# Weights of each stage loaded during earlier stages, vision weights combined in the patch tail, causal mask built from triangles

### What does this kernel compute?

```python
def reference(x, x_txt, ...):
    h = _L0_tok_ref(x, ...)                                   # patches, then 4 layers
    h = jnp.concatenate([h, _L0_txt_ref(x_txt, ...)], axis=1)
    h = h + _L0_attn_ref(_layernorm(h), Wq, Wk, Wv, Wo)       # 8 query heads, one key head
    h = h + _L0_ffn_ref(_layernorm(h), ...)                   # causal attention, 8 experts, top 2
    return h

# vision layer i
h = _ln(x, attn_ln_g[i], attn_ln_b[i])
q, k, v = jnp.split(h @ Wqkv[i], 3, axis=-1)                  # 4 heads of 64
a = jax.nn.softmax(jnp.einsum('bhqd,bhkd->bhqk', q, k) * scale, axis=-1)
x = x + jnp.einsum('bhqk,bhkd->bhqd', a, v) @ Wo[i] + bo[i]   # heads merged
h = _ln(x, ff_ln_g[i], ff_ln_b[i])
x = x + jax.nn.gelu(h @ W1[i] + b1[i], approximate=False) @ W2[i] + b2[i]
```

### What was edited?

Weights get classes of their own, with tiles that outlive one stage and a `load` that an earlier stage's SyncE program calls. Most lie at the right end of SBUF, so that they do not overlap the tiles of the stages in front. Vision weights of all four layers are loaded in the patch stage, and turned and combined there after the image loop; the vision layers are then unrolled in Python and use slices `[:, i]`. The text weights are loaded in the vision stage, Wv of joint attention in the text stage, the joint weights in its input stage, and all weights behind (output, causal, router, experts) in joint attention, after its first data loads. The clears of the vision stage move from VectorE to GpSimd. The vision output goes to a tile of its own, its stores are split at 16 rows, and their landing is awaited at the end of the text stage. The causal mask is no longer loaded as a whole: a 29 x 29 block per head is loaded and the rest is filled by memsets.

```diff
 # patch stage
+        m.vit_weights.load(sp, m.dram)
         sp.wait_ge(dve_w.sem, dve_w.at("x_clear"))
...
+        m.vit_weights.tensor(pe, ps, m.ident)
         phase_end(m, pe, ph)
...
-        act.wait_ge(dve_f.sem, dve_f.at("ss2"))
-        act.activation(tmp[:], var[:], ACT.Sqrt, bias=eps[:], scale=1.0 / DIM).then_inc(act_f.mark("std2"), 1)
+        def second_deviation():
+            act.wait_ge(dve_f.sem, dve_f.at("ss2"))
+            act.activation(tmp[:], var[:], ACT.Sqrt, bias=eps[:], scale=1.0 / DIM).then_inc(act_f.mark("std2"), 1)
+        m.vit_weights.scalar(act, ps, second_deviation)
 # VitWeights (15 loads of all layers; turn and combine as the loop did before)
+    def tensor(self, pe, ps, ident):
+        pe.wait_ge(self.landed, 16 * self.LOADS)
...
+        turn(0)
+        turn(1)
+        combine(0)
+        turn(2)
+        combine(1)
+        turn(3)
+        combine(2)
+        combine(3)
+    def scalar(self, act, ps, between):
...
+        copy_turned(0)
+        copy_turned(1)
+        between()
+        keep(0)
+        copy_turned(2)
+        keep(1)
+        copy_turned(3)
+        keep(2)
+        keep(3)
 # vision stage, SyncE
-        with sp.Fori(0, DEPTH) as i:
-            sp.wait_ge(dve_s.sem, dve_s.before("x_b2_1", i))
...
-            sp.dma_start(wqkv[:], m.dram["tok_Wqkv"][at].rearrange("l c n -> c (l n)")).then_inc(wts.sem, 16)
...
+        m.text_weights.load(sp)
         sp.wait_ge(dve_f.sem, dve_f.at("shift1"))
         for f in F2:
             for j in range(4):
-                sp.dma_start(m.dram["h_d"].rearrange("(g j t) c -> j t g c", j=4, t=T)[j, 0:NTOK, G * f:G * (f + 1)],
-                             xh[f][32 * j:32 * j + NTOK, :, 0]).then_inc(stored, 16)
-        sp.wait_ge(stored, 16 * 8)
+                dst = m.dram["h_d"].rearrange("(g j t) c -> j t g c", j=4, t=T)[j, 0:NTOK, G * f:G * (f + 1)]
+                for t0, t1 in ((0, 16), (16, NTOK)):
+                    sp.dma_start(dst[t0:t1], m.vit_out[f][32 * j + t0:32 * j + t1]).then_inc(m.vit_stored, 16)
 # vision stage, TensorE, ScalarE, VectorE
-        with pe.Fori(0, DEPTH) as i:
-            pe.wait_ge(wts.sem, wts.at(i))
...
+        for i in range(DEPTH):
...
-        for f in F2:
-            for z in (hT, tT, pr, pd, mixed, gl):
-                ins = dve.memset(z[f][:], 0.0)
-        ins.then_inc(dve_f.mark("clear"), 1)
 # vision stage, GpSimd
+        for f in F2:
+            for z in (hT, tT):
+                ins = pool.memset(z[f][:], 0.0)
+        ins.then_inc(pool_c.mark("turned"), 1)
+        for z in (pr, pd, mixed, gl):
+            for f in F2:
+                ins = pool.memset(z[f][:], 0.0)
+        ins.then_inc(pool_c.mark("rest"), 1)
 # ScalarE waits for "turned" before its first copies, ScalarE and VectorE for "rest" later in layer 0
 # text stage, SyncE
-        for dst, src in loads:
-            sp.dma_start(dst, src).then_inc(landed, 16)
...
+        m.joint_in_weights.load(sp)
...
+        sp.wait_ge(m.vit_stored, 16 * 16)
 # joint attention's input, SyncE (behind the loads of h)
+        m.joint_weights.load(sp)
 # joint attention, SyncE
-        for h in range(H):
-            sp.dma_start(wq[:, h // 4, h % 2, h // 2 % 2], m.dram["attn_Wq"][h * KD:(h + 1) * KD]).then_inc(wl, 16)
...
         for s in range(NBP):
             load_x(s, 0)
             load_v(s, 0)
+        m.joint_out_weights.load(sp)
+        m.causal_weights.load(sp)
+        m.causal_out_weights.load(sp)
+        m.expert_weights.load(sp)
         with sp.Fori(1, NP) as i:
 # causal stage, VectorE
+        dve.memset(mask[:], 0.0)
...
+        for a, k, w, o in WIDE:
+            for j in range(a, a + k):
+                if w > MB * (j + 1):
+                    dve.memset(mask[:, START[j] + MB * (j + 1):START[j] + w], MASKED)
...
         for a, k, w, o in WIDE:
-            ins = dve.tensor_copy(group(mask, a, k, w, o), mask32[:, a:a + k, 0:w])
+            for j in range(a, a + k):
+                ins = dve.tensor_copy(mask[:, START[j] + MB * j:START[j] + MB * j + MB], mask32[:])
```

More of the change, by code:

```diff
@@ new lines, with __init__, load @@
+class JointInWeights:
+    def __init__(self, nc, stack, whole, dram):
+        self.dram = dram
+        self.wv = stack.enter_context(nc.sbuf_tensor("ji_wv", [C, C], F32, side="right"))
+        self.landed = whole.enter_context(nc.semaphore("ji_landed"))
+    def load(self, sp):
+        sp.dma_start(self.wv[:], self.dram["attn_Wv"]).then_inc(self.landed, 16)
+class JointWeights:
+    H, KD, BU, KT, NBP = 8, 64, 4, T - 128, 4
+    LOADS = 9 + 6
+    def __init__(self, nc, stack, whole, dram):
+        sb = lambda n, s: stack.enter_context(nc.sbuf_tensor(n, s, F32, side="right"))
+        self.dram = dram
+        self.wq, self.wk = sb("jo_wq", [self.KD, 2, 2, 2, C]), sb("jo_wk", [self.KD, C])
+        D1 = self.KD + 1
+        self.v_tail = [sb(f"jo_v_tail{s}", [self.BU * self.KT, self.BU * D1]) for s in range(self.NBP)]
+        self.v_cross = [sb(f"jo_v_cross{k}", [self.BU * self.KT, self.BU * D1]) for k in range(self.NBP // 2)]
+        self.landed = whole.enter_context(nc.semaphore("jo_weights_landed"))
+    def load(self, sp):
+        for h in range(self.H):
+            sp.dma_start(self.wq[:, h // 4, h % 2, h // 2 % 2], self.dram["attn_Wq"][h * self.KD:(h + 1) * self.KD]).then_inc(self.landed, 16)
+        sp.dma_start(self.wk[:], self.dram["attn_Wk"]).then_inc(self.landed, 16)
+        for blocks in self.v_tail + self.v_cross:
+            sp.dma_start(blocks[:], self.dram["tail_blocks"]).then_inc(self.landed, 16)
@@ new lines, with __init__, load @@
+class JointOutWeights:
+    KT = 4
+    def __init__(self, nc, stack, whole, dram):
+        self.dram = dram
+        self.wo = stack.enter_context(nc.sbuf_tensor("po_wo", [C, 128, self.KT], F32, side="right"))
+        self.landed = whole.enter_context(nc.semaphore("po_weights_landed"))
+    def load(self, sp):
+        sp.dma_start(self.wo[:], self.dram["attn_Wo"].rearrange("o (p k) -> o p k", k=self.KT)).then_inc(self.landed, 16)
+class CausalWeights:
+    H, HD, KV, MB = 4, 16, 2, 29
+    LOADS = 14
+    def __init__(self, nc, stack, whole, dram):
+        sb = lambda n, s: stack.enter_context(nc.sbuf_tensor(n, s, F32, side="right"))
+        self.dram = dram
+        self.wq, self.wk, self.wv = sb("ca_wq", [self.H * self.HD, 2, C]), sb("ca_wk", [self.KV * self.HD, 2, C]), sb("ca_wv", [self.KV * self.HD, 2, C])
+        self.wo = sb("ca_wo_raw", [C, self.H * self.HD])
+        self.l1 = sb("ca_ln1", [2 * C, 1])
+        self.rope = [sb(f"ca_{n}", [128, 2 * T]) for n in ("cos", "cos_low", "sin", "sin_low")]
+        self.mask = sb("ca_mask32", [TM, self.MB])
+        self.landed = whole.enter_context(nc.semaphore("ca_weights_landed"))
+    def load(self, sp):
+        dram, HD, MB, landed = self.dram, self.HD, self.MB, self.landed
+        both = lambda w: w.unsqueeze(1).broadcast_to([w.shape[0], 2, C])
+        sp.dma_start(self.wq[:], both(dram["ffn_wq"])).then_inc(landed, 16)
+        sp.dma_start(self.wk[:], both(dram["ffn_wk"])).then_inc(landed, 16)
+        sp.dma_start(self.wv[:], both(dram["ffn_wv"])).then_inc(landed, 16)
+        for k in range(2):
+            sp.dma_start(self.l1[C * k:C * k + C], dram["ffn_ln1_w"].rearrange("(c o) -> c o", o=1)).then_inc(landed, 16)
+        sp.dma_start(self.wo[:], dram["ffn_wo"]).then_inc(landed, 16)
+        for k, name in enumerate(("rope_cos", "rope_sin")):
+            sp.dma_start(self.rope[2 * k][:], dram[name]).then_inc(landed, 16)
+            sp.dma_start(self.rope[2 * k + 1][HD:128], dram[name][0:128 - HD]).then_inc(landed, 16)
+        by_query = dram["causal_mask"].rearrange("p (j t) -> (p j) t", t=T).rearrange("(q r) t -> q r t", r=self.H)
+        for h in range(self.H):
+            sp.dma_start(self.mask[MB * h:MB * h + MB], by_query[0:MB, h, 0:MB]).then_inc(landed, 16)
@@ new lines, with __init__, load @@
+class CausalOutWeights:
+    NE = 8
+    LOADS = 3
+    def __init__(self, nc, stack, whole, dram):
+        sb = lambda n, s: stack.enter_context(nc.sbuf_tensor(n, s, F32, side="right"))
+        self.dram = dram
+        self.rw, self.l2, self.desc = sb("fo_router", [self.NE, C]), sb("fo_ln2", [C, 1]), sb("fo_desc", [TM, self.NE])
+        self.landed = whole.enter_context(nc.semaphore("fo_weights_landed"))
+    def load(self, sp):
+        sp.dma_start(self.rw[:], self.dram["ffn_router_w"]).then_inc(self.landed, 16)
+        sp.dma_start(self.l2[:], self.dram["ffn_ln2_w"].rearrange("(c o) -> c o", o=1)).then_inc(self.landed, 16)
+        sp.dma_start(self.desc[:], self.dram["descending"].partition_broadcast(TM)).then_inc(self.landed, 16)
@@ new lines, with __init__, load @@
+class ExpertWeights:
+    NE, HID, KF = 8, 170, 128
+    KT = HID - KF
+    LOADS = 8
+    def __init__(self, nc, stack, whole, dram):
+        sb = lambda n, s: stack.enter_context(nc.sbuf_tensor(n, s, F32, side="right"))
+        NE, KF, KT = self.NE, self.KF, self.KT
```

(91 more changed lines are left out.)

314 lines of the change are left out of this document (157 added, 157 removed).

### Where does the old version spend its time?

How to read it: one execution, slowest core, us unless ns; L and a number is a source line. 1 busy time by engine, 2 the same in 40 slices (tenths; PEclk the granted TensorE clock), 3 DMA queues, 4 the chain that set the end, 5 groups by cost and what they waited for, 6 DMA issues and landing times.

```text
span 2442.4 us, 38593 instructions
## 1 busy us (share of the span) xinstructions
PE 1781.0 (73%) x10700; PEld 1269.4 (52%) x10700; DVE 1228.4 (50%) x2358; ACT 829.8 (34%) x1797; POOL 312.6 (13%) x216
## 2 busy tenths in 40 slices
PE   6936666660546366999999997834888854899998
PEld 6935555540213234888888886413777743233332
DVE  4354353451346523566666563062888833555555
ACT  2203233230231112555555553131444421333333
POOL 0000000000000000000000000001444300755452
PEclk9998566665767656999999999965999955999999
DMA  6500000003000321111111113612000012754541
GB/s 119 103 12 1 7 0 6 6 0 99 0 0 0 76 64 46 48 51 49 49 49 49 50 49 101 216 45 50 20 19 19 10 22 54 141 121 98 122 100 38
DMA packets 162099, 128.96 MB, mean 53 GB/s; under 512 B 91952, under 2 KB 140524, under 8 KB 160556
## 3 DMA queue, kind: packets, MB, share of 16 engines
q1 hardware_dynamic: 162060, 128.50, 21.9%
HBM read 94.62 MB, written 33.56 MB: 52 GB/s over the span
## 4 chain that ended last, share of the span: by engine, by line
PE 62%; DVE 16%; issue 6%; DMA 6%; ACT 6%; SPq 4%; DVEq 0%; ACTq 0%; POOL 0%; POOLq 0%
PE banks L2382 8%; PE banks L1351 7%; PE banks L208 5%; PE banks L2395 4%; PE banks L1363 3%; PE banks L1377 3%; PE banks L1339 3%; PE banks L1804 3%; PE banks L1375 2%; PE banks L1573 2%; ACT jo_pr L1429 2%; PE banks L455 1%; DMA po_cx<-ctx_d 1%; PE banks L2110 1%; PE banks L1817 1%
## 5 line engine op out<-in xcount | busy, mean ns | idle before, releaser
L1471 DVE TENSOR_REDUCE jo_max<-banks 116x4 f32<-116x580 f32 x160 | 121.9, 762 | 199.1 <-PE banks L1351 199.1
L2514 POOL TENSOR_TENSOR ex_gz<-ex_z,ex_gate_rows 64x928 f32<-64x928 f32 x80 | 178.2, 2257 | 181.0 <-DMA ex_gate_rows<-gates_d 180.4
L2450 ACT ACTIVATE ex_silu<-banks 128x464 f32<-128x464 f32 (+2 forms) x220 | 122.5, 557 | 222.8 <-PE banks L2383 222.8
L1351 PE MATMUL banks<-jo_x,jo_q 128*116 128x290 f32 x640 | 194.9, 427 | 1.4 <-ACT jo_q L1420 0.9
L2033 POOL TENSOR_TENSOR ca_k<-ca_t 128x290 f32<-128x290 f32 x32 | 25.6, 801 | 1328.1 <-DVE ca_t L1970 1328.1
L2382 PE MATMUL banks<-ex_z,ex_wup 64*128 64x464 f32 x320 | 168.6, 608 | 7.3 <-issue 7.3
L2383 PE MATMUL banks<-ex_gz,ex_wup 64*128 64x464 f32 x320 | 168.7, 609 | 0.0
L1351 PEld LDWEIGHTS banks<-jo_x,jo_q 128*116 128x116 f32 x640 | 157.2, 279 | 9.6 <-issue 6.1
L1377 PEld LDWEIGHTS banks<-jo_v,jo_pt 128*116 128x116 f32 x1280 | 155.2, 182 | 12.8
L2491 DVE TENSOR_TENSOR ex_hid<-banks,ex_silu 128x464 f32<-128x464 f32 x160 | 101.5, 640 | 107.6 <-ACT ex_silu L2450 106.0
L1377 PE MATMUL banks<-jo_v,jo_pt 128*116 128x65 f32 x1280 | 149.2, 259 | 0.0
(11 more groups left out here) (436 smaller groups left out, 3557.3 us busy)
## 6 DMA issues: line engine op xcount, KB each, us to landing
po_cx<-ctx_d SPq DMA_DIRECT2D x64, 290.0 KB, 3.7
ex_gate_rows<-gates_d SPq DMA_DIRECT2D x20, 928.0 KB, 7.0
ctx_d<-jo_ctx SPq DMA_DIRECT2D x64, 280.0 KB
img<-in_x SPq DMA_DIRECT2D x96, 128.0 KB, 3.6
ex_gate_tail<-gates_d SPq DMA_DIRECT2D x160, 76.1 KB
jo_x<-xt_d SPq DMA_DIRECT2D x128, 36.2 KB, 2.0
ca_z<-zt_d SPq DMA_DIRECT2D x64, 72.5 KB, 2.2
ex_z<-zt_d SPq DMA_DIRECT2D x40, 116.0 KB, 2.6
```

Source lines behind the costliest of these rows:

```text
L1351: mm = pe.matmul(ps[0:TM, 2 * u + k, 0:2 * T], q[s][:].rearrange("c s h -> c (s h)")[:, j::NJ], xs[s][:].rearrange("p f s -> p (f s)"), st ...
L1471: dve.tensor_reduce(mx[u][:].rearrange("p (j r) -> p j r", r=2), scored, X, ALU.max).then_inc(dve_sc.mark(f"max{n}"), 1)
L2450: act.activation(silu[n % 3][0:k], ps[0:k, 2 * (n % 3), 0:N], ACT.Silu).then_inc(act_s.mark(f"s{n}"), 1)
L2514: pool.tensor_tensor(gz[s][low, 2 * k:2 * k + 2].rearrange("c e (j p) -> c e j p", j=JG), z[s][low].rearrange("c (j p) -> c j p", j=JG).un ...
```

### How long did it take before?

| what | value |
|---|---|
| time, median of 3 runs | 2434.9 us (2433.36 to 2435.6) |
| profiled execution, own time | 2444.19 us |
| its span | 2442.4 us |
| PE busy | 1781.0 us (73%) |
| DVE busy | 1228.4 us (50%) |
| ACT busy | 829.8 us (34%) |
| POOL busy | 312.6 us (13%) |
| chain that ended last, by engine | PE 62%, DVE 16%, issue 6%, DMA 6%, ACT 6%, SP's queue 4% |

### What was expected?

Nine stages run serially behind five-engine barriers, so whatever ends last at a border is paid in full. Savings of 42 - 2 + 13 + 33 + 10 + 20 + 3 + 8 + 2 = 129 us, less 4, gave 2310 us, range 2284 to 2342.

### Faster or slower?

Run time went down by 6.0%.

The changed kernel takes 2289.4 us (median of four runs, 2285.07 to 2296.89) against 2435.3 us for the kernel before beside it: a ratio of 0.9404, with a 95% interval of 0.9377 to 0.9431. The forecast was 2310 us. So the time fell by 146 us where 125 were forecast. The profiled execution's own time is 2296.89 us, its span 2295.0 us, 147.4 us shorter than the span before.

A forecast was written before the change was run, and what follows sets the result against it.

The forecast's parts named there:

- Vision layer borders: Between vision layers: waits for thirteen loads, then weight turning and combining, gone from three borders; about 14 us each, 42 gained.
- Clears: Vision stage's start: twelve clears, about 20 us, run on GpSimd beside normalisation; assumed 30 us there delays score copies; 13 gained.
- Combining in the patch tail: End of patch stage: combining vision weights there runs beside VectorE's normalisation; charged 2 us.
- Text: Text stage's start: with tokens resident, it starts when the vision stores are issued, not when tokens land; 33 us gained.
- Joint attention: Joint stage's start: last weight block no longer awaited, but the stage's own tile needs 3 us more; 10 us gained.
- Causal: Causal stage's start: first projection no longer waits for the mask landing at 1690.6, only clears done near 1670; 20 us gained.
- Router: Router's border: 3 us gained.
- Experts: Experts' border: last weight, landing at 2070.3 us, no longer awaited, and gates leave earlier; 8 us gained.
- Two small loads: Two small loads taken off the path: 2 us gained.
- Given back: Joint loop: 26 early loads stand ahead of its loads and stores in SyncE's queue, half a microsecond or more each; 4 us lost.
- both of the expectations written for it: Combining back in each layer: theory, about 6 us each over four layers, about 2310; rival, hidden, 2289 or up to 3 less.

### Why was the prediction right, and where its terms were off?

The main cause of the fall of 146 us is the one forecast: nine stages, and four layers in one of them, stood at their borders waiting for transfers and set-up that nothing else covered, and the change takes these off the path. In the trace before, TensorE stood 15.6 us for a layer's last weight and VectorE 31.2 us for the text stage's tokens; both waits are gone. Putting single parts back into the changed kernel returned, by the ratios of the times, 33 us for the text weights' loads, 21 for the vision clears on VectorE and 21 for the vision layers' loads. For the causal stage's loads and for combining in each layer the times alone give 8 us each, at the edge of what they separate; the trace gives 6.7 us and, at the end of the vision stage, 5.6. The rest is read from the traces alone and was not tried: the joint stage's start (11.5 us), the router's and experts' (5.4 together), the vision stores' issue and landing (7.4), and that the mask is smaller (12.9, by difference). Some 8 us are not of this cause: 5.2 inside the vision layers and 2.8 inside the text stage, where the same products took less time.

Term by term:

- **Vision layer borders, forecast 42 us: 43.2 measured over three layers, 38.0 of them at the borders.** The mechanism held: TensorE had idled 15.6 us for the layer's last weight and then turned and combined weights while both normalised halves were waiting. But no single one of the two things cost this. With only the loads put back the three borders took 21.7 us more, with only the combining put back 8.8; by difference 7.5 came of the one standing behind the other. That the sum fits so well is partly luck: 5.2 us lie inside the layers, which I had as unchanged. There the products of the probabilities with the activations, up to the output product, took 34.0 us in the first three layers together instead of 39.3; in layer 1 the granted clock was 0.85 over them, and 0.65 before.
- **Clears, forecast 13 us: 26.4 measured at layer 0. This is the step that failed most.** I assumed that GpSimd takes 30 us for the twelve clears and that the first score copies would wait for them. The clears took GpSimd 17.8 us, to 183.8 us, and the first score copies start at 190.5, so they held up none: GpSimd fills 128x2048 f32 in 1.80 us, VectorE in 1.76. On VectorE the clears had also lasted a little longer than I read: the last ended at 184.8 us, 21.3 after the first began. With the clears back on VectorE layer 0's first scores came 20.6 us later. The Trainium skill, "GPSIMD Engine Reference", section "Engine selection", has GpSimd about twice as slow as VectorE in elementwise work with two inputs and at roughly line rate with one. It gives nothing for a fill, which has no input; here the two engines fill alike. The other 5.7 us are a term that I left out: layer 0 too had combined its weights ahead of its scores, and I counted three borders where there are four starts. With combining back in the layers the stretch from vision's first VectorE instruction to layer 0's first scores took 26.15 us instead of 20.50.
- **Combining in the patch tail, forecast -2 us: -3.6 measured.** The barrier at the end of the patch stage waits for ScalarE's last copy of combined weights; with the combining taken out of the tail the vision stage began 3.5 us earlier.
- **Text, forecast 33 us: 38.7 measured.** With the text loads alone put back, 31.4 us returned between the vision stage's last addition and the text stage's first sum, so the loads' part, 31.7 of the 33, was right. What I had too small is the stores. That their landing is no longer awaited gave 3.3 us, where I had about 1.3; and I did not count their issue: from a tile of their own and split into 16 rows and 1, all sixteen are issued in 9.22 us, where eight of 17 rows had taken 13.28. Which of the two edits makes the issue shorter was not tried.
- **Joint attention, forecast 10 us: 11.5 measured.** As argued, the stage now starts with its own first tile, which lands at 822.1 us, and not with the last weight block.
- **Causal, forecast 20 us: 19.6 measured.** The size was right, and I did not say which half of the edit brings it: with the causal loads put back at the stage's start 6.7 us returned, so the small mask is, by difference, 12.9.
- **Router, forecast 3 us: 3.0 measured.** From the causal stage's last products to the output's squares 8.05 us passed before and 5.08 now. Counted from the causal stage's first scores it is 3.8, since 0.9 us lies in that stage's loop.
- **Experts, forecast 8 us: 2.4 measured. The step was wrong.** I took the last weight's landing (2070.3 us) for what the stage waited for. The chain is another: the gates are turned, stored, and read back as rows; GpSimd multiplies the tokens by them; then the first product. Before, the gates' store was issued 5.2 us after their turning began, behind eight weight loads in SyncE's queue; now 2.0 us after. These 3.2 us are all that the early loads can give, and the rest of the way from the store's issue to the product is 14.4 us before and 14.8 after.
- **Two small loads, forecast 2 us: 1.2 measured.** Wv at the joint input's start and Wo at the joint output's start had been issued ahead of the stage's own data: from the last store's landing to the issue of these data 0.97 us passed before and 0.36 now at the input, and at the output 0.6 us went in the same way. The other 2.8 us that the stretch behind text's first sum lost are not loads: TensorE's 322 products there were busy for 114.1 us instead of 116.9, at a mean granted clock of 0.74 instead of 0.73.
- **Given back, forecast -4 us: nothing.** The 26 early loads were issued from 834.4 to 848.9 us, just behind the first scores, and the joint loop's next loads at 849.7; from its first scores to the landing of its last result the stage took 560.8 us, against 560.5 before. Nor did the unrolled vision code cost anything that can be seen: the layer periods fell by a little more than forecast.

The largest misses went one way: clears and layer 0 gave 13.4 us more than forecast and the text stage 5.7 more, experts 5.6 less, and nothing of the 4 was given back. So the time came out 21 us under the forecast and 5 us above the lower end of the range.

One thing was against both of the expectations written for it. With combining back in each layer the projections start 5.7 us later in the layer, but the three layers together lost only 6.0 us. TensorE, having just done the weights' products, ran the 16 projections in 4.23 us at a granted clock of 1.00 (2.4 GHz) in two of these layers and in 6.11 us in the third. In the changed kernel, after 4.28 us of idling, it was granted 0.50 (1.2 GHz) for the same projections, which took 7.62 us in all three. That the earlier work raised the clock fits these rows, but is not shown: in layer 0 the projections took 7.6 us with and without it. Why the runs of the changed kernel spread more (2285 to 2297 us) than those of the kernel before (2433 to 2437) stays open.

### What carries over to other kernels?

At a border that a barrier guards, list what the first useful instruction waits for in order of landing, and price each removal down to the next thing on the list: here the experts' weights were not first in line and gave 2.4 us, while the text stage's tokens were and gave 31. Loads and the set-up that needs them, done one behind the other, cost more at a border than the sum of both (38 us against 22 and 9), so try moving the two together. Before assuming that another engine is slow at an operation, look for a row of that operation on it; an assumed 30 us was 17.8, and off the path.

### What did the runs show of the hardware?

- GpSimd fills as fast as VectorE: 1.80 against 1.76 us for 128x2048 f32.
- Beside GpSimd's fills one small VectorE instruction was slow: the 128x8 tensor_scalar that scales the mean took 0.97 us for the first half, ending as the fill ended (167.78 and 167.74 us), and 0.53 us for the second half, ending at 173.02 us, the fill at 172.99; with no fill beside it, it takes 0.17 us. The reductions and two-input operations beside the fills kept their 0.69 us. The Trainium skill, "SBUF — State Buffer", section "SBUF: two separate sides", describes a port pair that VectorE and GpSimd share and that one of them holds for a whole instruction; these rows agree with it.
- With set-up work on TensorE just ahead of them, the same 16 projections took 4.23 us in two layers and 6.11 us in a third, at granted clocks of 1.00 and, in the third, 0.65; after an idle of 4.28 us they took 7.62 us at 0.50. It is not a rule of every layer: in layer 0 they took 7.59 us behind the set-up, though the profile's row reads 1.00, and once they took 5.82 us with no set-up ahead.
